# Experts of a mixture layer on one core: up and gate of the next group ahead of a group's down-projection

## The chip, the core and the metric

The kernel runs on one core of a Trainium2 chip. The metric is the time of one execution on the device in microseconds (us). The core has TensorE (PE in the profile; PEld is its weight load), VectorE (DVE), ScalarE (ACT), GpSimd (POOL) and SyncE (SP), which here issues all the loads. Each engine runs its own list of instructions in order; they wait for each other on semaphores.

## The reference, cut to what matters

A layer of normalised blocks over 4096 positions of width 256: a feed-forward, a scanned convolution, a feed-forward, a slot mixture, an attention and the slot mixture again. The slot mixture is the part that counts here. Sixteen learned slot queries pool the sequence, each of the sixteen slots goes through an expert of its own, and the sequence attends to the slots:

```python
o = q + _mha(q, x, x, d_Wq, d_bq, d_Wk, d_bk, d_Wv, d_bv, d_Wo, d_bo)       # pool: 16 slots of width 256
os = o.reshape(Bx, E, S, D)                                                 # E = 16 experts, one slot each
h = _layernorm(os, ...)
u = silu(einsum('besd,edf->besf', h, e_W1) + e_b1)                          # F = 1024
g = silu(einsum('besd,edf->besf', h, e_Wg) + e_bg)
y = einsum('besf,efd->besd', u * g, e_W2) + e_b2
o = o + y.reshape(Bx, NS, D)
out = _mha(x, o, o, c_Wq, c_bq, c_Wk, c_bk, c_Wv, c_bv, c_Wo, c_bo)         # the sequence attends to the slots
```

Every expert has 256 x 1024 weights for up, as many for gate and 1024 x 256 for down, all in float32 and each used for one row.

## The kernel before

The program is a row of stages: feed-forward, scan layer, feed-forward, slot mixture (`slots(0)`), attention, slot mixture again (`slots(1)`). A stage is one block, and a block begins when all engines have left the one ahead. `slots(inst)` is `pool_pairs`, `experts` and `cross`. Only `experts`, and the loads that it shares with `pool_pairs`, are touched.

**Groups and units.** The sixteen experts are taken in four groups (`GROUPS`) of four, j = 0 to 3, which lie side by side in PE's columns. A group's weights are six units of 2 MB: two halves of W1 (up), two of Wg (gate), two of W2 (down), so 24 units (`UNITS`) a stage. They go through `ring`, six slots (`RING`) of 128 x 4096 float32.

**Loads.** `unit_loads` (lines 649 to 663) runs on SP. Unit u goes to slot u % 6. From the seventh unit on, SP first waits until enough units are used: `unit_used` is raised by PE as it finishes with a unit, in PE's order. `pool_pairs` issues the first six units; `experts` issues the others and behind them the read of `y16`.

**PE in `experts`** (lines 925 to 967), for each group: up, two units of 16 matmuls into PSUM banks 0 and 1 (line 940, m = 0); gate, two units into banks 2 and 3 (m = 1); after each of the two PE waits for its own matmuls and raises `u_up` or `g_up`. Then "picks" (line 954): 16 matmuls of four columns, which turn the saved rows of up and gate into columns in bank 4. Then down (line 962): two units of 16 matmuls with one weight column each, into bank 5 or 6. The profile counts each of these float32 matmuls as two records: 32 a block for up, gate and picks, 32 for a unit of down.

**The other engines.** VectorE copies up from PSUM into `ug` (line 1039, `u_saved`), adds the bias to the picked columns (1041, `biased`), multiplies silu(u) by silu(g) (1045, `gated16`, for which PE's down waits) and saves the row of y of the group before (`save_y`, 1030). ScalarE copies gate into `ug` (899, `g_saved`) and applies silu (901). When y of the last group is saved, SP gathers it (889), and the stage goes on with a short chain of small matmuls to the cross attention.

Of the kernel before, what the change touches and what calls it, by code (L numbers as in the profile page):

```python
# [15 lines left out]
KD = D // P  # L16
TILES = T // P
CH = 512
NCH = T // CH
TPC = CH // P  # L20
F = 1024
# [7 lines left out]
GROUPS = 4  # L29
RING = 6  # L30
UNITS = 6 * GROUPS
# [69 lines left out]
def program(nc, A, out, ctx):  # L101
# [9 lines left out]
    def sem(name):  # L111
        if name not in sems:
            sems[name] = ctx.enter_context(nc.semaphore(name))
        return sems[name]
# [24 lines left out]
    ps = ctx.enter_context(nc.psum_tensor("ps", [P, 8, CH], f32))  # L139
# [494 lines left out]
    def slots(inst):  # L634
        n8 = inst * NCH
        first = inst == 0
        with ExitStack() as s3:
# [9 lines left out]
            experts(inst, ring, zs, rsum, xq, xb, xm)  # L647
            cross(inst, n8, nbuf, nT, xq, xb, xm)

    def unit_loads(sp, inst, ring, units):  # L650

        for u in units:
            g, kind, half = u // 6, u // 2 % 3, u % 2
            use = inst * 4 * 6 + u
            if use >= RING:
                sp.wait_ge(sem("unit_used"), use - RING + 1)
            dst = ring[:, u % RING, :]
            if kind < 2:
                src = A[("e_W1", "e_Wg")[kind]].rearrange("(j g) (k p) f -> g k p j f", g=GROUPS, p=P)[g, half]
                sp.dma_start(dst.rearrange("p (j f) -> p j f", j=4), src).then_inc(sem(f"unit_loaded{u % RING}"), 16)  # L660
            else:
                src = A["e_W2"].rearrange("(j g) (h p c) d -> g h p j (c d)", g=GROUPS, h=2, c=4)[g, half]
                sp.dma_start(dst.rearrange("p (j f) -> p j f", j=4), src).then_inc(sem(f"unit_loaded{u % RING}"), 16)
# [195 lines left out]
    def experts(inst, ring, zs, rsum, xq, xb, xm):  # L859

        W = dW
        with ExitStack() as s5:
# [8 lines left out]
            hT = sb("e_hT", [P, KD, 32], stack=s5)  # L871
            ug = sb("ug", [P, 2, F], stack=s5)
# [8 lines left out]
            a0, p0, v0, g0 = inst * 2, inst * 6, inst * 9, inst * GROUPS  # L881
            with nc.Block() as block:
# [8 lines left out]
                @block.scalar  # L891
                def _(act):
                    act.wait_ge(sem("o_var"), inst + 1)
                    nc.scalar.activation(r16[:, :], m16[:, 1:2], ACT.Sqrt, bias=eps[0:E, :]).then_inc(sem("o_root"), 1)
                    act.preload_act_table(ACT.Silu)
                    for g in range(GROUPS):
                        act.wait_ge(sem("g_up"), g0 + g + 1)
                        act.wait_ge(sem("picked"), g0 + g)
                        nc.scalar.activation(ug[:, 1, :], ps[:, 2:4, :].rearrange("p b c -> p (b c)"), ACT.Copy).then_inc(sem("g_saved"), 1)
                        act.wait_ge(sem("biased"), g0 + g + 1)  # L900
                        nc.scalar.activation(ua[:, :, :, :], ua[:, :, :, :], ACT.Silu).then_inc(sem("silu_done"), 1)

                @block.tensor
                def _(pe):

                    for c in range(2):
                        for k in range(KD):
                            i = nc.tensor.matmul(ps[:, 0, c * D:(c + 1) * D], zs[:, k, c * P:(c + 1) * P], W["d_Wv"][:, k, :],
                                                 start=(k == 0), stop=(k == KD - 1))
                    i.then_inc(sem("slot_pe"), 1)  # L910
                    pe.wait_ge(sem("slot_dve"), v0 + 1)
                    for c in range(KD):
                        for k in range(2):
                            i = nc.tensor.matmul(ps[:, 1, c * E:(c + 1) * E], rm[:, k, c * P:(c + 1) * P], slotsel[:, :],
                                                 start=(k == 0), stop=(k == 1))
                    i.then_inc(sem("slot_pe"), 1)
                    pe.wait_ge(sem("slot_dve"), v0 + 2)
                    for k in range(KD):
                        i = nc.tensor.matmul(ps[0:E, 2, 0:D], aT[:, k, :], W["d_Wo"][:, k, :], start=(k == 0), stop=(k == KD - 1))
                    i.then_inc(sem("slot_pe"), 1)  # L920
                    pe.wait_ge(sem("slot_dve"), v0 + 3)
                    for k in range(KD):
                        i = nc.tensor.transpose(ps[:, 7, k * E:(k + 1) * E], h16[:, k * P:(k + 1) * P], ident[0:E, 0:E])
                    i.then_inc(sem("slot_pe"), 1)
                    pe.wait_ge(sem("slot_dve"), v0 + 4)
                    u = 0

                    def arrived():
                        before = inst * ((UNITS - u % RING + RING - 1) // RING)
                        pe.wait_ge(sem(f"unit_loaded{u % RING}"), 16 * (before + u // RING + 1))  # L930

                    for g in range(GROUPS):
                        for m in range(2):
                            if g or inst:
                                pe.wait_ge(sem(("u_saved", "g_saved")[m]), g0 + g)
                            for k in range(KD):
                                arrived()
                                for b in range(2):
                                    for j in range(4):
                                        i = nc.tensor.matmul(ps[32 * j:32 * j + 32, 2 * m + b, :], hT[:, k, :],  # L940
                                                             ring[:, u % RING, j * F + b * CH:j * F + (b + 1) * CH],
                                                             start=(k == 0), stop=(k == KD - 1))
                                if k == 0:
                                    i.then_inc(sem("unit_used"), 1)
                                u += 1
                            i.then_inc(sem("unit_used"), 1)
                            pe.wait_ge(sem("unit_used"), inst * UNITS + u)
                            pe.sem_inc(sem(("u_up", "g_up")[m]), 1)
                        pe.wait_ge(sem("u_saved"), g0 + g + 1)
                        pe.wait_ge(sem("g_saved"), g0 + g + 1)  # L950
                        for m in range(2):
                            for f in range(KF):
                                at = (f // 4) * CH + f % 4
                                i = nc.tensor.matmul(ps[:, 4, (m * KF + f) * 4:(m * KF + f + 1) * 4],
                                                     ug[:, m, at:at + 4 * (P - 1) + 1:4], pick[:, g, :], start=True, stop=True)
                        i.then_inc(sem("picked"), 1)
                        pe.wait_ge(sem("gated16"), g0 + g + 1)
                        for half in range(2):
                            arrived()
                            for c in range(4):  # L960
                                for j in range(4):
                                    i = nc.tensor.matmul(ps[32 * j:32 * j + 1, 5 + g // 2, (g % 2) * D:(g % 2 + 1) * D],
                                                         ac[:, 4 * half + c, j:j + 1],
                                                         ring[:, u % RING, j * F + c * D:j * F + (c + 1) * D],
                                                         start=(half + c == 0), stop=(half + c == 4))
                            i.then_inc(sem("unit_used"), 1)
                            u += 1
                    pe.wait_ge(sem("slot_dve"), v0 + 5)
                    for k in range(KD):
                        i = nc.tensor.transpose(ps[:, 7, k * E:(k + 1) * E], o16[:, k * P:(k + 1) * P], ident[0:E, 0:E])  # L970
# [22 lines left out]
                def _(dve):  # L993
# [31 lines left out]
                    nc.vector.tensor_copy(hT[:, :, 0:E], hp)  # L1025
                    nc.vector.tensor_copy(hT[:, :, E:2 * E], hp).then_inc(sem("slot_dve"), 1)
                    def save_y(g):
                        dve.wait_ge(sem("unit_used"), inst * UNITS + 6 * (g + 1))
                        for j in range(4):
                            i = nc.vector.tensor_copy(ys[32 * j:32 * j + 1, g * D:(g + 1) * D],  # L1030
                                                      ps[32 * j:32 * j + 1, 5 + g // 2, (g % 2) * D:(g % 2 + 1) * D])
                        return i

                    for g in range(GROUPS):
                        if g:
                            save_y(g - 1)
                        dve.wait_ge(sem("u_up"), g0 + g + 1)
                        dve.wait_ge(sem("picked"), g0 + g)
                        nc.vector.tensor_copy(ug[:, 0, :], ps[:, 0:2, :].rearrange("p b c -> p (b c)")).then_inc(sem("u_saved"), 1)
                        dve.wait_ge(sem("picked"), g0 + g + 1)  # L1040
                        nc.vector.tensor_tensor(ua[:, :, :, :].rearrange("p m f j -> p m (f j)"),
                                                ps[:, 4, 0:2 * KF * 4].rearrange("p (m x) -> p m x", m=2),
                                                eb[:, :, g, :, :].rearrange("p m f j -> p m (f j)"), ALU.add).then_inc(sem("biased"), 1)
                        dve.wait_ge(sem("silu_done"), g0 + g + 1)
                        nc.vector.tensor_tensor(ac[:, :, :], ua[:, 0, :, :], ua[:, 1, :, :], ALU.mult).then_inc(sem("gated16"), 1)
                    save_y(GROUPS - 1).then_inc(sem("y_rows"), 1)
# [804 lines left out]
```

## Time and profile before

| What | Value |
| --- | --- |
| time, median of 3 runs | 4259.91 us (4258.1 to 4259.97) |
| the profiled execution: time, span | 4259.39 us, 4257.6 us |
| busy, share of the span | PE 92%, DVE 79%, ACT 59%, POOL 8% |
| mean granted clock of TensorE | 0.944 |
| moved by DMA | 187.62 MB, mean 44 GB/s |
| first run of the experts' groups | 807.50 us (first matmul of up) to 915.60 us (end of the last down) |
| second run of the experts' groups | 4020.47 us to 4127.22 us |

The profile is one execution. A line of the timeline is: start, duration, engine, line of the kernel, operation, out<-in, shape, count, and in brackets how long the engine stood idle before and for what. A line of the windows gives, for a stretch, the busy time of each engine with its instructions, then TensorE's granted clock (1 is 2.4 GHz, 0.5 is 1.2 GHz), the busy share of the DMA engines and the bytes moved per time.

### The profile page before, as it was taken

The numbers are of one execution on the slowest core, as the hardware profiler recorded it, in microseconds if no ns is written. First come the engines' busy times: TensorE is split into PE (matmuls) and PEld (weight loads), VectorE is DVE, ScalarE is ACT, GpSimd is POOL, SyncE is SP. The second block draws the span as 40 slices with busy tenths as digits, with TensorE's granted clock in tenths as the row PEclk, the third lists the DMA queues.
The fourth block names the chain that finished last, engine by engine and source line by source line (L and its number), as shares of the span: only waits on it lengthen the run. The fifth ranks groups of instructions, "written<-read, shape, count | busy, mean of one in ns | idle before, by whom it ended". The sixth has DMA issues, their size and how long they took to land. (4 is left out here: it accounts for less than half of the span.)

```text
span 4257.6 us, 76504 instructions
## 1 busy us (share of the span) xinstructions
PE 3917.1 (92%) x25948; PEld 1544.1 (36%) x25948; DVE 3355.8 (79%) x5748; ACT 2494.4 (59%) x4666; POOL 349.6 (8%) x401
## 2 busy tenths in 40 slices
PE   8985798878869999999999999999999999998878
PEld 5643465546412222222222222222222222224546
DVE  3248553327989999999999999999999999973416
ACT  1243112202315888888888888888888888885202
POOL 0013310000550000000000000000000000000001
PEclk9997899878958999999999999999999999999879
DMA  3000003350321101101001011011011011002271
GB/s 95 0 0 0 0 0 118 149 208 22 118 52 23 28 9 27 25 11 27 19 17 27 10 26 27 5 31 27 5 30 28 5 27 31 5 9 85 112 282 40
DMA packets 85534, 187.62 MB, mean 44 GB/s; under 512 B 20472, under 2 KB 45592, under 8 KB 82248
## 3 DMA queue, kind: packets, MB, share of 16 engines
q1 hardware_dynamic: 85320, 184.35, 14.3%
q8 instruction: 185, 3.03, 0.3%
q14 instruction: 29, 0.24, 0.0%
HBM read 162.39 MB, written 17.04 MB: 42 GB/s over the span
## 5 line engine op out<-in xcount | busy, mean ns | idle before, releaser
L1733 DVE TENSOR_REDUCE mp<-ps 128x1 f32<-128x512 f32 x4096 | 2539.8, 683 | 48.6 <-PE ps L1619 31.9
L1538 ACT ACTIVATE pb<-ps 128x512 f32<-128x512 f32 x4096 | 2113.1, 604 | 547.8 <-PE ps L1684 547.6
L1619 PE MATMUL ps<-k_high,q_high 64*128 64x512 bf16 x4096 | 1438.3, 388 | 46.1 <-DMA k_high<-qk_parts 35.0
L1684 PE MATMUL ps<-q_high,k_high 64*128 64x512 bf16 x4096 | 1312.5, 379 | 0.0
L1679 PE MATMUL ps<-q_rest,k_rest 35*128 35x512 bf16 x4096 | 1225.4, 380 | 0.0
L1639 PE MATMUL ps<-pb,vst 128*32 128x512 f32 x8200 | 1092.4, 605 | 0.7 <-ACT pb L1538 0.7
L1679 PEld LDWEIGHTS ps<-q_rest,k_rest 35*128 35x128 bf16 x4096 | 305.2, 93 | 990.2 <-ACT pb L1538 839.0
L1619 PEld LDWEIGHTS ps<-k_high,q_high 64*128 64x128 bf16 x4096 | 383.6, 94 | 647.8 <-DVE mp L1733 494.6
L1684 PEld LDWEIGHTS ps<-q_high,k_high 64*128 64x128 bf16 x4096 | 383.1, 95 | 100.0 <-issue 0.3
L243 ACT ACTIVATE hT<-ps,b 128x512 f32<-128x512 f32 x128 | 87.9, 687 | 312.0 <-PE ps L267 312.0
L1639 PEld LDWEIGHTS ps<-pb,vst 128*32 128x32 f32 x8200 | 161.4, 108 | 236.3 <-ACT pb L1538 197.6
L267 PE MATMUL ps<-nT,w 128*128 128x512 f32 x512 | 227.3, 603 | 6.4 <-DVE nT L349 6.4
L275 PE MATMUL ps<-w,hT 128*128 128x256 f32 x1024 | 224.8, 380 | 0.0
L275 PEld LDWEIGHTS ps<-w,hT 128*128 128x128 f32 x1024 | 193.3, 190 | 27.2
L366 DVE SCALAR_TENSOR_TENSOR X<-ps,X 128x1024 f32 x16 | 19.6, 1225 | 185.8 <-PE ps L275 185.8
L267 PEld LDWEIGHTS ps<-nT,w 128*128 128x128 f32 x512 | 99.0, 194 | 125.6 <-issue 124.8
L1562 POOL TENSOR_TENSOR osb<-osb,invb 128x512 f32<-128x512 f32 x32 | 40.7, 1273 | 978.3 <-DMA invb<-inverse_sums 978.3
L349 DVE COPY nT<-ps 128x1024 f32<-128x1024 f32 x18 | 22.0, 1221 | 91.7 <-PE ps L156 91.7
L1124 POOL TENSOR_TENSOR X<-X,bo_half 128x1024 f32 x16 | 37.6, 2348 | 672.9 <-DVE s_nbuf L148 371.2
L156 PE MATMUL ps<-ident,nbuf 128*128 128x128 f32 x216 | 33.9, 308 | 60.8 <-DVE nbuf L148 59.7
L164 DVE BATCH_NORM_STATS2 st<-X 128x6 f32 (+1 forms) x200 | 70.2, 413 | 13.6 <-DVEq L70 12.8
L1558 POOL COPY vst<-V 128x128 f32 (+1 forms) x64 | 18.5, 292 | 753.0 <-PE ps L1639 752.9
(307 smaller groups left out, 2668.7 us busy)
## 6 DMA issues: line engine op xcount, KB each, us to landing
ring<-in_e_W SPq DMA_DIRECT2D x16, 2048.0 KB, 18.2
ring_again<-in_e_W SPq DMA_DIRECT2D x16, 2048.0 KB, 19.2
ring<-in_e_Wg SPq DMA_DIRECT2D x8, 2048.0 KB, 22.9
k_high<-qk_parts SPq DMA_DIRECT2D x64, 256.0 KB, 4.2
ring_again<-in_e_Wg SPq DMA_DIRECT2D x8, 2048.0 KB, 22.6
qk_parts<-part SPq DMA_DIRECT2D x32, 384.0 KB, 2.6
k_rest<-qk_parts SPq DMA_DIRECT2D x64, 128.0 KB, 6.0
invb<-inverse_sums SPq DMA_DIRECT2D x32, 256.0 KB
```

Of the source, the lines that this page charges most:

```text
L164: i = nc.vector.bn_stats(st6[:, t, :], src[:, ds(chunk * TPC + t, 1), :])
L243: nc.scalar.activation(hT[:, f, :], ps[:, 2 + f % 4, :], ACT.Relu, bias=b1[:, f:f + 1]).then_inc(sem("relu_done"), 1)
L267: i = nc.tensor.matmul(ps[:, 2 + f % 4, :], w1[:, k, f * P:(f + 1) * P], nT[:, par, k, :], start=(k == 0), stop=(k == KD - 1))
L275: i = nc.tensor.matmul(ps[:, 6 + t // 2, (t % 2) * D:(t % 2 + 1) * D], hT[:, f, t * P:(t + 1) * P], w2[:, f, :], start=(f == 0), stop=(f = ...
L1124: nc.gpsimd.tensor_tensor(xc, xc, bo_half[:, None, :].to_broadcast([P, TPC, D]), ALU.add).then_inc(sem("xbias_added"), 1)
L1538: nc.scalar.activation(pb[:, (4 * kt + j) % PRING, :], ps[:, SC + j, :], ACT.Exp).then_inc(sem("exp_done"), 1)
L1562: nc.gpsimd.tensor_tensor(osb[:, :], osb[:, :], invb[:, :], ALU.mult).then_inc(sem("out_normed"), 1)
L1619: nc.tensor.matmul(ps[:, bank(slot), :], q_high[rows, b, block:block + P], k_high[rows, b, c:c + CH], start=True, stop=True).then_inc(sem( ...
L1639: i = nc.tensor.matmul(ps[32 * j:32 * j + 32, AV, :], vst[:, kt, :], pb[:, (4 * kt + j) % PRING, :], start=(kt == 0), stop=(kt == KT - 1))
L1679: nc.tensor.matmul(ps[:, SC + j, :], k_rest[r:r + LOW_ROWS, b, keys], q_rest[r:r + LOW_ROWS, b, queries], start=True, stop=False)
L1684: nc.tensor.matmul(ps[:, SC + j, :], k_high[r:r + ROW_TILE, b, keys], q_high[r:r + ROW_TILE, b, queries], start=False, stop=True).then_inc ...
L1733: nc.vector.tensor_reduce(mp[:, tile, c:c + 1], ps[:, MB + (k + phase) % MRING, :], AX.X, ALU.max).then_inc(sem("slot_used"), 1)
```

## The change

The units get a new order, the same for PE and for the loads: up 0, gate 0, then for each next group up, gate and behind them the down units of the group before, and at the end the last down. On PE the body of the loop is cut into `up(g, m)`, `picks(g)` and `down(g)`, and runs as up 0, gate 0, then for each g: up g+1, picks g, gate g+1, down g. The semaphores `u_up` and `g_up` go, with PE's wait for its own matmuls after each block; VectorE and ScalarE wait on `unit_used` instead. VectorE copies up of g+1 between the bias and the product of g. Bytes, matmuls, tiles, banks and the ring stay.

```diff
+    def unit_order():
+        order = [(0, 0), (0, 1)]
+        for g in range(1, GROUPS):
+            order += [(g, 0), (g, 1), (g - 1, 2)]
+        order.append((GROUPS - 1, 2))
+        return [(g, kind, half) for g, kind in order for half in range(2)]
+    ORDER_OF_UNITS = unit_order()
+    def units_until(g, kind):
+        return ORDER_OF_UNITS.index((g, kind, 1)) + 1
     def unit_loads(sp, inst, ring, units):
         for u in units:
-            g, kind, half = u // 6, u // 2 % 3, u % 2
+            g, kind, half = ORDER_OF_UNITS[u]
...
-                        act.wait_ge(sem("g_up"), g0 + g + 1)
+                        act.wait_ge(sem("unit_used"), inst * UNITS + units_until(g, 1))
                         act.wait_ge(sem("picked"), g0 + g)
...
-                            pe.wait_ge(sem("unit_used"), inst * UNITS + u)
-                            pe.sem_inc(sem(("u_up", "g_up")[m]), 1)
+                    def picks(g):
                         pe.wait_ge(sem("u_saved"), g0 + g + 1)
                         pe.wait_ge(sem("g_saved"), g0 + g + 1)
...
+                    def down(g):
+                        nonlocal u
                         pe.wait_ge(sem("gated16"), g0 + g + 1)
...
+                    up(0, 0)
+                    up(0, 1)
+                    for g in range(GROUPS):
+                        if g + 1 < GROUPS:
+                            up(g + 1, 0)
+                        picks(g)
+                        if g + 1 < GROUPS:
+                            up(g + 1, 1)
+                        down(g)
...
-                        dve.wait_ge(sem("unit_used"), inst * UNITS + 6 * (g + 1))
+                        dve.wait_ge(sem("unit_used"), inst * UNITS + units_until(g, 2))
...
+                    def save_up(g):
+                        dve.wait_ge(sem("unit_used"), inst * UNITS + units_until(g, 0))
+                        dve.wait_ge(sem("picked"), g0 + g)
+                        nc.vector.tensor_copy(ug[:, 0, :], ps[:, 0:2, :].rearrange("p b c -> p (b c)")).then_inc(sem("u_saved"), 1)
+                    save_up(0)
                     for g in range(GROUPS):
                         if g:
                             save_y(g - 1)
-                        dve.wait_ge(sem("u_up"), g0 + g + 1)
-                        dve.wait_ge(sem("picked"), g0 + g)
-                        nc.vector.tensor_copy(ug[:, 0, :], ps[:, 0:2, :].rearrange("p b c -> p (b c)")).then_inc(sem("u_saved"), 1)
                         dve.wait_ge(sem("picked"), g0 + g + 1)
...
+                        if g + 1 < GROUPS:
+                            save_up(g + 1)
                         dve.wait_ge(sem("silu_done"), g0 + g + 1)
```

## Rows read from the trace of the kernel before

**Rows 1.** The page: 40 slices of the span, DMA busy tenths and rate
```profile
DMA  3000003350321101101001011011011011002271
GB/s 95 0 0 0 0 0 118 149 208 22 118 52 23 28 9 27 25 11 27 19 17 27 10 26 27 5 31 27 5 30 28 5 27 31 5 9 85 112 282 40
```
**Rows 2.** Windows across the first run; last three columns: granted clock, DMA share, GB/s
```profile
core 0: us, PE busy (x) PEld busy (x) DVE busy (x) ACT busy (x) POOL busy (x), PEclk, DMA share, GB/s
...
813.00:823.00 10.00, 8.49 (x57) 5.93 (x53) 1.23 (x1) 1.02 (x1) 0.00 (x0) 0.93 0.98 392
823.00:833.00 10.00, 9.17 (x81) 5.02 (x84) 0.47 (x3) 0.26 (x1) 0.00 (x0) 0.55 1.03 410
...
863.00:873.00 10.00, 5.56 (x28) 2.59 (x25) 0.00 (x0) 1.02 (x1) 0.00 (x0) 0.82 1.02 409
...
903.00:906.00 3.00, 3.00 (x15) 3.00 (x14) 0.00 (x0) 0.00 (x0) 0.00 (x0) 0.60 0.80 321
```
**Rows 3.** Windows across the second run
```profile
4026.00:4036.00 10.00, 8.68 (x55) 6.17 (x51) 0.93 (x1) 1.02 (x1) 0.00 (x0) 0.88 1.02 403
...
4106.00:4116.00 10.00, 6.84 (x41) 3.63 (x33) 0.00 (x0) 1.02 (x1) 0.00 (x0) 0.84 1.03 408
```
**Rows 4.** Timeline of SP's queue, first run: when the loads were issued
```profile
811.20 2.31 SPq L660 DMA_DIRECT2D ring<-in_e_W  x2
815.24 2.08 SPq L660 DMA_DIRECT2D ring<-in_e_Wg  x2
830.30 3.00 SPq L663 DMA_DIRECT2D ring<-in_e_W  x2
```
**Rows 5.** Waits of PE, 807 to 917 us: total, times, longest
```profile
PE ps L940 <- DMA ring<-in_e_Wg: 10.7, 4, 3.3
PE ps L954 <- ACT ug L899: 5.3, 4, 1.3
...
PE ps L962 <- DVE ac L1045: 3.3, 4, 0.8
PE ps L940 <- PE ps L940: 0.5, 2, 0.3
```
**Rows 6.** Timeline of PE at the end of the first run
```profile
891.85 1.92 PE L940 MATMUL ps<-ring,e_hT 128*32 128x512 f32 x16 [3.28 <-DMA ring<-in_e_Wg]
...
896.86 3.55 PE L940 MATMUL ps<-ring,e_hT 128*32 128x512 f32 x16 [3.09 <-DMA ring<-in_e_Wg]
...
901.75 7.60 PE L954 MATMUL ps<-pick,ug 128*128 128x4 f32 x32 [1.34 <-ACT ug L899]
...
910.18 5.42 PE L962 MATMUL ps<-ring,ac 128*1 128x256 f32 x64 [0.83 <-DVE ac L1045]
```
**Rows 7.** Timeline of PE at the end of the second run
```profile
4109.80 1.92 PE L940 MATMUL ps<-ring_again,e_hT_again 128*32 128x512 f32 x16 [1.84 <-DMA ring_again<-in_e_Wg]
4113.05 7.60 PE L954 MATMUL ps<-pick,ug_again 128*128 128x4 f32 x32 [1.33 <-ACT ug_again L899]
4121.48 5.74 PE L962 MATMUL ps<-ring_again,ac_again 128*1 128x256 f32 x64 [0.83 <-DVE ac_again L1045]
```
**Rows 8.** Timeline of the first group: copy of up, gate block, saving of y
```profile
813.24 1.23 DVE L1039 COPY ug<-ps 128x1024 f32<-128x1024 f32 x1 [5.80 <-PEq L948]
813.26 3.64 PE L940 MATMUL ps<-ring,e_hT 128*32 128x512 f32 x32 [0.19 <-PE ps L940]
...
832.94 1.72 DVE L1030 COPY ys<-ps 1x256 f32<-1x256 f32 x4 [6.35 <-PE ps L962]
```
**Rows 9.** Windows inside two down-projections, columns as in rows 2
```profile
850.00:855.00 5.00, 4.97 (x48) 1.73 (x52) 0.00 (x0) 0.00 (x0) 0.00 (x0) 0.50 1.03 411
...
914.00:916.00 2.00, 1.60 (x32) 0.48 (x24) 0.32 (x1) 0.00 (x0) 0.00 (x0) 1.00 0.03 8
```
**Rows 10.** Timeline: the longest of the eight down-projections
```profile
850.03 6.47 PE L962 MATMUL ps<-ring,ac 128*1 128x256 f32 x64 [0.83 <-DVE ac L1045]
```
**Rows 11.** Window of the preload in the pool stage, columns as in rows 2
```profile
700.00:710.00 10.00, 6.18 (x28) 5.21 (x27) 5.16 (x15) 1.02 (x1) 0.00 (x0) 0.67 1.02 413
```

More of the change, by code:

```diff
@@ L928, in arrived, with up @@
                     def arrived():
[L929 to L945, printed above, removed]
+                        earlier = inst * ((UNITS - u % RING + RING - 1) // RING)
+                        pe.wait_ge(sem(f"unit_loaded{u % RING}"), 16 * (earlier + u // RING + 1))
+                    def up(g, m):
+                        nonlocal u
+                        if g or inst:
+                            pe.wait_ge(sem(("u_saved", "g_saved")[m]), g0 + g)
+                        for k in range(KD):
+                            arrived()
+                            for b in range(2):
+                                for j in range(4):
+                                    i = nc.tensor.matmul(ps[32 * j:32 * j + 32, 2 * m + b, :], hT[:, k, :],
+                                                         ring[:, u % RING, j * F + b * CH:j * F + (b + 1) * CH],
+                                                         start=(k == 0), stop=(k == KD - 1))
                             i.then_inc(sem("unit_used"), 1)
-                            pe.wait_ge(sem("unit_used"), inst * UNITS + u)
-                            pe.sem_inc(sem(("u_up", "g_up")[m]), 1)
+                            u += 1
+                    def picks(g):
                         pe.wait_ge(sem("u_saved"), g0 + g + 1)
@@ L956, in _ @@
                         i.then_inc(sem("picked"), 1)
+                    def down(g):
+                        nonlocal u
                         pe.wait_ge(sem("gated16"), g0 + g + 1)
```

## The prediction

> **What bounds the kernel now.** I read the page's slices first: PE is busy 92% of the span, but in two of the 40 slices the DMA row stands at its highest, 5 and 7 tenths, with 208 and 282 GB/s [rows 1]. There lie the two runs of the experts stage, some 110 us each, and only they contain the lines of the diff that take part (the preload is the one exception, below). So I read windows of 10 us across each of them. From 813 to 903 us no window moves less than 392 GB/s, and the eight from 823 on stand at 408 to 410 whether PE works 9.2 us of 10 or 5.6 [rows 2]; the second run repeats it from 4026 (403) to 4116 (408) [rows 3]. The ring has six slots of 2 MB, so of 24 units six are there beforehand and 18 must pass in the stage: 18 x 2.097 MB = 37.7 MB, at 409 GB/s 92.3 us, 5.13 us a unit. From the rates in the windows the stream of the first run ends at 903 + 321 x 3 / 409 = 905.4 us, and 92.3 us before that, at 813.1, it began: 2 us after the release of the first slot let SP issue the seventh load at 811.20 [rows 4]. **There is no gap in it.** PE waits are there too (for the gate's copy by ScalarE 5.3 us, for the gate product 3.3 us, for Wg 10.7 us per run [rows 5]), but a PE wait that a busy stream covers is worth nothing: it ends, and PE waits for a load instead. What the stage can still lose is what lies before the first release and after the last landings.
>
> **The end of the stage now.** The last unit of Wg in the first run lets PE start at 896.86. Then the rest is serial: 16 matmuls 3.55 us, the copy by ScalarE, picks of group 3 from 901.75 for 7.60 us, bias, silu and product, and the down-projection from 910.18 for 5.42 us, to 915.60 [rows 6]. That last Wg unit is the 22nd of the stream. The 23rd and 24th, W2 of group 3, follow at some 5.0 us each (891.85 to 896.86 is the distance of two neighbours): they are there by about 906.9, before they are asked for. In the second run PE starts on the 22nd at 4109.80, picks begin at 4113.05, the down-projection at 4121.48, ending 4127.22 [rows 7].
>
> **The change, part by part.** *Loads' order.* The bytes, the number of loads, the ring and the rule of release stay; W2 of group g moves behind W1 and Wg of group g+1. Loads and use have the same order, so slot after slot is released as before. The seventh load still waits for the first unit of W1 of group 0: 811.20 again, at no change. The six units preloaded are now W1, Wg of group 0 and W1 of group 1 instead of W2, of the same size, fetched under the pool stage. Price of this part: 0, as long as the queue never runs dry. I follow that: units 0 to 3 are released by 817 as now [rows 4]; units 4 and 5 now by the up-projection of group 1, one block of 3.64 us later [rows 8], at about 820.6 instead of in the down-projection at 830.30 and after. Six loads are then queued, enough from 813 to 843.9. The next release comes after picks of group 0 (7.60) and gate matmuls (3.6), at about 832, where 842 would do for 2 us from issue to first data: **10 us in hand**, against 1 us now (four loads queued by 817 last to 833.6, and the next is issued at 830.30). Later PE holds one unit with five queued behind it, 25 us of transfer, and its longest stretch without a release is the 7.6 us of picks.
>
> *PE's order.* Nothing is computed more or less. Up of group g+1 moves ahead of picks of g, gate of g+1 ahead of down of g. That hides the ScalarE copy and the gate chain for groups 0 to 2. All this time goes into waits for loads, so it is worth 0. The wait-and-increment after each block on PE goes too (0.5 us in all between up and gate [rows 5]): covered likewise. If the stream did not cover these, they would be worth 9.1 us per run.
>
> *Waits on the other engines.* VectorE now copies up of g+1 (1.23 us [rows 8]) between bias and product of g. Queued behind it is the product, for which PE's down of g waits; but PE has the gate block of g+1, at least 1.92 us x 2, in front of that. Group 3 has no such copy. The saving of y of g-1 (1.7 us [rows 8]) stands ahead of the bias of g, as before, and ends under the 7.6 us of picks. ScalarE copies gate of g+1 after silu of g; picks of g+1 are a down and an up block away. SP has only the read of y behind its loads, which waits for the last rows anyway. All of it 0. If the cover were gone, the added copy would cost 1.2 us in each of three groups.
>
> *The tail.* Here the order matters. The last entries are up 3, picks 2, gate 3, down 2, then picks 3 and down 3; in the stream Wg of group 3 comes 19th and 20th of 24 and **the 22nd unit is now the second half of W2 of group 2**. So after the same landing at 896.86 PE does half a down-projection (32 of its 64 records), then picks at once, since the copies were made long before. How long this half takes depends on the clock: 48 records took 4.97 us at a granted clock of 0.50, 32 took 1.60 at 1.00 [rows 9]; so 3.3 or 1.6 us. No row shows a down-projection that waits for its weights, so I keep both ends and take the middle, 2.45. Then picks start sooner by 4.89 - 2.45 = 2.4 us (1.6 to 3.3) in the first run and 3.25 - 2.45 = 0.8 us (-0.05 to 1.65) in the second, where the block on the 22nd unit already ran in 1.92 us. The last two units are present, so the gate chain (0.83) and down 3 follow as now. The eight downs of the trace took from 5.4 us, as the last of the first run (5.42 [rows 6]), to 6.47 [rows 10]; the two last ones were short, 5.42 and 5.74. I take the middle, 5.94, so 0.7 us is given back in all (between 0.4 gained and 1.8 lost). Sum: 2.4 + 0.8 - 0.7 = **2.5 us**, against the profiled run of 4259.39 (its span 4257.6 and 1.8 around it; 0.5 below the median of the runs): 4256.9. Ends: 4254.1 to 4259.6.
>
> **A rule weighed.** Behind the same wait of 3.1 to 3.3 us the 16 matmuls took 1.92 us at 891.85 and 3.55 us at 896.86 [rows 6], so both levels occur with waits between landings. The Trainium skill, "TensorE: Matmul & The Clock Gate", section "Why this matters for your kernels", warns of a loop in which every burst of matmuls waits for a DMA, because PE then runs at the lower clock. This order makes such a loop of every unit; by that rule the half down and down 3 would both run at 1.2 GHz, which is the second rival; this case's trace agrees in the one block and not in the other.
>
> **Rivals.** (1) *PE is the bound after all* and all its inner waits fall away: 5.3 + 3.3 + 0.5 = 9.1 us per run, 18.2 in all, 4241. The waits speak for it; the even 408 to 410 GB/s against it. Chance 0.04. (2) *The lower clock eats the tail*: the half down 3.3 and down 3 at 6.6 us (64 records at 4.97 / 48). First run 4.89 + 5.42 - 9.9 = 0.4 gained, second 3.25 + 5.74 - 9.9 = 0.9 lost: 4259.9, with the scatter up to 4260.8. Chance 0.14. (3) *The other side, the stream runs dry*: between the release of units 4 and 5 and that of unit 6, since the picks now stand between two blocks that release. It costs what the release comes later than 842, once or per group; the kernel is slower than before from 2.5 us of gaps, by more than 0.2% from 11 us. With gaps of 12 us: 4269. The 10 us in hand speak against it. Chance 0.03. (4) *A deeper queue streams faster*: six loads instead of four wait. With six queued the preload ran at 413 GB/s [rows 11], so the rows give 1% at best, 1.8 us in both runs, within my range; to pass 0.2% beside the tail, 6 of the two streams' 185 us must go, for which the rate must reach 423, 4250. No window here comes near it. Chance 0.02. The Trainium skill, "DMA: Bandwidth & Descriptors", section "Bandwidth", names 435 GB/s as the ceiling of the ports; at that rate the estimate is 5.5 us less per run, 4246. No run here shows that rate. (5) *The last chain hangs on the 24th unit alone*: 906.9 plus half a down, 908.5 to 910.2, and 4121.4 to 4123.1 in the second: 9.5 to 12.9 us gained, 4248. For that picks 3 must run before down 2, and PE's order has them behind it. Chance 0.03.
>
> **How the numbers follow.** The forecast has 0.74. A change of this kernel's time can be told from none at about 0.2%, 8.5 us, so the forecast and rival 2 are both "same": 0.88; faster 0.09 (rivals 1, 4 and 5), slower 0.03. The range from 4253.5 to 4260.8 holds forecast and rival 2 with the 1.9 us between the runs shown.
>
> **What would show it.** Right: windows of the stage at 408 to 411 GB/s without a hole and the stream over about 92 us after the first release; the waits of picks for the ScalarE copy gone, and PE's waits for loads grown by about as much; picks of group 3 directly behind the second half of down 2, 1.6 to 3.3 us after a landing; the stage 0 to 3 us shorter. Wrong: a window in the middle under 400 GB/s, PE waiting for no load in groups 2 and 3, or down 3 waiting for its own weights.

## The result and the profile after

| What | Before | After |
| --- | --- | --- |
| median of 16 runs each | 4258.5 us (4257.02 to 4259.97) | 4250.14 us (4245.05 to 4259.56) |
| the profiled execution: time, span | 4259.39, 4257.6 us | 4248.29, 4246.5 us |
| experts, first run: first up to end of last down | 807.50 to 915.60: 108.1 us | 806.88 to 911.73: 104.9 us |
| experts, second run | 4020.47 to 4127.22: 106.7 us | 4011.70 to 4117.02: 105.3 us |
| from the first stage's end to the second's start | 3104.9 us | 3100.0 us |
| behind the second stage | 130.4 us | 129.5 us |

The ratio is 0.9983 [0.9975, 0.999]: a gain of 8.4 us at the medians where 2.5 were forecast, and a time 3.4 us under the range. The spread grew as well: before, 16 runs lie within 2.95 us, after within 14.5, and four of them (4257.32 to 4259.56) are as long as before. Of the 11.1 us between the two profiles 4.7 lie in the experts and **4.9 in the stretch between them, in which the change touches nothing but the order of the preload**; 0.6 and 0.9 lie ahead and behind.

Windows across the first experts stage, columns as in rows 2:

```profile
813.00:823.00 10.00, 10.00 (x76) 5.30 (x69) 0.77 (x1) 1.02 (x1) 0.00 (x0) 1.00 1.01 401
823.00:833.00 10.00, 10.00 (x61) 5.46 (x65) 1.45 (x3) 0.51 (x2) 0.00 (x0) 0.66 1.01 406
833.00:843.00 10.00, 5.23 (x76) 1.63 (x68) 1.68 (x4) 0.78 (x1) 0.00 (x0) 1.00 1.03 410
...
893.00:903.00 10.00, 8.96 (x90) 6.41 (x82) 1.68 (x4) 1.02 (x1) 0.00 (x0) 1.00 1.02 408
903.00:906.00 3.00, 2.61 (x12) 2.52 (x11) 0.23 (x1) 0.09 (x1) 0.00 (x0) 0.50 0.64 255
```

The stream has no hole: 401 to 410 GB/s in every window, and an end at 903 + 255 x 3 / 409 = 904.9 us, where it was 905.4; the first up-projection began 0.6 us sooner. The new order moves no load faster. SP's queue (timeline, first run) shows why it stays full:

```profile
810.58 2.33 SPq L673 DMA_DIRECT2D ring<-in_e_Wg  x2
814.25 2.08 SPq L676 DMA_DIRECT2D ring<-in_e_W  x2
817.69 2.43 SPq L673 DMA_DIRECT2D ring<-in_e_W  x2
830.52 6.10 SPq L673 DMA_DIRECT2D ring<-in_e_Wg  x2
```

Six loads are issued by 820.1 (820.6 was forecast) and the next at 830.52 (832 forecast). PE's waits in that stage, to be held against rows 5:

```profile
PE ps L953 <- DMA ring<-in_e_W: 12.8, 4, 3.3
...
PE ps L976 <- DMA ring<-in_e_W: 2.5, 3, 1.1
PE ps L976 <- DVE ac L1074: 0.8, 1, 0.8
```

ScalarE's copy is gone as a wait (5.3 us), and the wait for the product stands once instead of four times. The waits for loads grew from 10.7 to 15.3 us (12.8 and 2.5). In all 19.8 us of waits in rows 5 became 16.1; the 3.7 us between them are about what the stage is shorter by (3.2). The end of the stage, timeline of PE, first run and then second:

```profile
896.14 1.91 PE L976 MATMUL ps<-ring,ac 128*1 128x256 f32 x32 [1.04 <-DMA ring<-in_e_W]
897.98 7.63 PE L965 MATMUL ps<-pick,ug 128*128 128x4 f32 x32
906.44 5.29 PE L976 MATMUL ps<-ring,ac 128*1 128x256 f32 x64 [0.83 <-DVE ac L1074]
...
4101.61 1.91 PE L976 MATMUL ps<-ring_again,ac_again 128*1 128x256 f32 x32 [1.32 <-DMA ring_again<-in_e_W]
4103.45 7.63 PE L965 MATMUL ps<-pick,ug_again 128*128 128x4 f32 x32
4111.91 5.11 PE L976 MATMUL ps<-ring_again,ac_again 128*1 128x256 f32 x64 [0.83 <-DVE ac_again L1074]
```

Half a down waits for the 22nd unit, takes 1.91 us, and picks follow directly: from landing to picks 1.84 us where it was 4.89 [rows 6]. So in this profile the tail does what the prediction said. The other part is in the cross stage, where PE computes the attention scores of four groups of positions (a block of four records each), waits 2.72 us for VectorE's `pr`, and computes the next four. Before, timeline and a window of that place (first run):

```profile
956.50 0.28 PE L1167 MATMUL ps<-xb,ones 3*128 3x256 bf16 x1
959.50 2.05 PE L1166 MATMUL ps<-xq,s_nT 128*128 128x256 f32 x4 [2.72 <-DVE pr L1213]
...
968.67 1.09 PE L1177 MATMUL ps<-ident,pr 128*128 128x128 f32 x8
```
```profile
959.50:969.00 9.50, 9.50 (x23) 5.39 (x24) 4.05 (x7) 0.94 (x1) 2.35 (x1) 0.53 0.00 0
```

And after:

```profile
952.55 0.28 PE L1196 MATMUL ps<-xb,ones 3*128 3x256 bf16 x1
955.55 1.10 PE L1195 MATMUL ps<-xq,s_nT 128*128 128x256 f32 x4 [2.72 <-DVE pr L1242]
...
960.61 1.09 PE L1206 MATMUL ps<-ident,pr 128*128 128x128 f32 x8
```
```profile
955.50:961.00 5.50, 5.45 (x24) 3.47 (x25) 4.10 (x7) 0.99 (x1) 1.14 (x1) 1.00 0.00 0
```

The same instructions behind the same wait of 2.72 us: before, the granted clock behind it is 0.53 and a block takes 2.05 us; after, it is 1.00 and a block takes 1.10. From the end of the wait to the transposes of `pr` it is 9.17 us and 5.06: **4.1 us shorter**. In the second cross stage the clock falls in both profiles.

### The profile page after: what moved, and what is told of

The parts are those of the page before. It is cut to its first block and busy times, and to the rows that moved or that the text cites. A ratio compares the mean times of both kernels' runs of the same rounds, so it can differ in the third digit from the quotient of the medians.

```text
span 4246.5 us, 76488 instructions
## 1 busy us (share of the span) xinstructions
PE 3916.0 (92%) x25948; PEld 1541.4 (36%) x25948; DVE 3352.9 (79%) x5748; ACT 2494.4 (59%) x4666; POOL 349.6 (8%) x401
## 5 line engine op out<-in xcount | busy, mean ns | idle before, releaser
L148 DVE TENSOR_SCALAR nbuf<-X,mv,rstd 128x256 f32 (+1 forms) x112 | 73.7, 720 | 7.4 <-DVE rstd L309 3.7
```

The lines of the kernel that those rows point to most:

```text
L148: last = nc.vector.tensor_scalar(dst[:, t:t + 1, :], src[:, ds(k, 1), :], m[:, ds(k, 1), 0:1], r[:, ds(k, 1)], ALU.subtract, ALU.mult)
```

## The experiments

Theory A: the stream bounds the stage, the tail gives 2 to 4 us, and the rest comes from the first cross stage, where TensorE's clock falls or not with the time at which the stage starts. Rival B: the experts alone give it all. All medians below stand beside those of the kernel before on the same chip, and ratios are to it.

**e1, the kernel before with its clock held in both cross stages.** Eight extra matmuls, whose result nobody reads, fill the wait for `pr`:

```diff
 def step(n, par, tail):
+    if isinstance(n, int) and n == 0:
+        for r in range(8):
+            nc.tensor.matmul(ps[:, 6, 0:D], ident[:, :], xm[:, 0, :], start=True, stop=True)
     if not tail:
         score(n + 2, par)
```

> The kernel before, with eight extra 128x256 matmuls of PE at the start of the cross stage's first step, in the 2.72 us in which PE waits for VectorE; their result is never read. They do the work of no other instruction and leave the rest as it is. In the profile of before the four score blocks behind that wait ran at a granted clock of 0.50 (2.05 us each), in the profile of the changed kernel at 1.00 (1.10 us each), from the same wait. Theory A (the clock in the cross stage, which the change only moves in time, gave some 4 us of the profiled 11.1): the score blocks run in 1.1 us each, the first cross stage is 4 us shorter, about 4254 against 4258.5. Theory B (the whole gain comes from the new order inside the experts): nothing is gained here, 4258 to 4259.

Measured: 4252.02 us against 4259.16, ratio 0.9984 [0.9975, 0.9993]. The timeline of PE:

```profile
956.07 3.72 PE L1173 MATMUL ps<-xm,ident 128*128 128x256 f32 x16
959.62 1.03 PE L1166 MATMUL ps<-xq,s_nT 128*128 128x256 f32 x4
```

The stretch between the experts stages lost 4.4 us and the part behind the second 3.7, with the experts at 108.2 and 107.9. So the price of the fall is real and some 4 us a stage; with the loads' and PE's order untouched, filling the wait in both cross stages brings 7.1 us at the medians, nearly what the whole change brought with the fall gone from one of them. B falls.

**e2, the changed kernel with the same eight matmuls.**

> The changed kernel with the same eight extra matmuls in the cross stage. Theory A: with the cross stage's clock held up in both, the order is worth only what the two experts stages show in the profiles, 3.3 + 1.4 = 4.7 us: about 4249, that is 4.7 us less than the same edit of the kernel before, and the runs spread less than the 14 us of the changed kernel. Theory B: 8.4 us less than the same edit of before, 4250 against 4258.5.

Measured: 4248.84 us, ratio 0.9972 [0.9962, 0.9982]. With the clock held in both kernels the change is worth 3.2 us, near the 2.5 forecast (the intervals of the two overlap, so the size is not sharp). The spread stayed, 4243.88 to 4254.22: not all of it comes from the wait that is filled. The profiled execution, the slowest of the nine, shows the dear end of the tail:

```profile
897.29 3.52 PE L976 MATMUL ps<-ring,ac 128*1 128x256 f32 x32 [2.84 <-DMA ring<-in_e_W]
900.74 7.63 PE L965 MATMUL ps<-pick,ug 128*128 128x4 f32 x32
909.20 6.22 PE L976 MATMUL ps<-ring,ac 128*1 128x256 f32 x64 [0.83 <-DVE ac L1074]
```

Half a down 3.52 us and the last down 6.22, as in the prediction's second rival; the stages took 107.7 and 107.3 us.

**e3 and e4, a seventh slot of the ring**, before and after. The slot lies on buffers that idle in the experts stage and is loaded when that stage starts.

```diff
-RING = 6
+RING = 7
...
-nbuf = sb("s_nbuf", [P, 2, TPC, D], stack=s3)
+nbuf = slots7[:, RING - 1, 0:2 * F].rearrange("p (a t d) -> p a t d", a=2, t=TPC)
...
-unit_loads(sp, inst, ring, range(RING))
+unit_loads(sp, inst, ring, range(AHEAD_UNITS))   # 6; the experts issue the other 18
```

> The kernel before with a ring of seven slots; the seventh lies on the two buffers of normalised rows and their transposes, which are idle in the experts stage, so it is filled right at that stage's start, 13 us before the first slot comes free. Order and matmuls are those of before. Theory A (the stream of loads bounds the stage): one unit of 5.13 us less has to pass behind the first release, in each of two stages: 10.3 us less, 4248, give or take the 4 us of the cross stage's clock. Rival (PE's own chain of waits bounds the stage): no change, 4258.

Measured: 4244.2 us, ratio 0.9966 [0.9952, 0.9979]. The stages took 101.8 and 101.5 us. The loads begin ahead of the first up-projection instead of behind it (SP's queue):

```profile
798.34 13.47 SPq L662 DMA_DIRECT2D ring<-in_e_W  x2
813.58 2.46 SPq L662 DMA_DIRECT2D ring<-in_e_Wg  x2
```

A stage that shrinks by 6.3 and 5.2 us when its stream starts earlier, with PE's order as it was, is bound by the stream.

> The changed kernel with the same seventh slot. Theory A: again 10.3 us less than without it, 4240, give or take the 4 us of the cross stage's clock. If the new order had made PE the bound, no change against the changed kernel, 4250.

Measured: 4243.86 us, ratio 0.9961 [0.9948, 0.9975]. By the profile the stages are 3.9 and 3.6 us shorter than in the changed kernel, less than e3 gained, and the clock falls again in the first cross stage: the stretch between is 3104.5 us, 4.5 more, which gives over half of the 7.5 back. The stream itself gained as much as in e3: counted from the first up-projection, PE starts on the 22nd unit of the first stage 4.7 us sooner here and 4.6 in e3. The rest is the speed of PE behind it: in e3 the block on that unit took 1.92 us instead of 3.55, here the last down took 6.13 instead of 5.29.

**e5 and e6, the kernel before with the first cross stage a little later**: one or three additions on VectorE, whose results nobody reads (0.41 us for one), ahead of the copy that lets the cross stage begin.

```diff
+nc.vector.tensor_tensor(y16[:, :], o16[:, :], o16[:, :], ALU.add)
 nc.vector.tensor_copy(xm[:, :, :], ps[:, 3, :]...).then_inc(sem("slot_dve"), 1)
```

> The kernel before with one more instruction of VectorE, an addition of 16x256 (0.41 us in the profile of before), just ahead of the last copy of the experts stage, so that the cross stage starts 0.4 us later, in both runs; its result is not read. Theory A (the time of the cross stage depends on the moment at which it starts, since the granted clock falls in one of its waits or does not): the time does not move by +0.8; where the clock no longer falls in the 2.72 us wait, a cross stage loses 4 us, so between 4251 and 4260. Rival (the cross stage costs the same wherever it starts): 4259.1 + 0.8 = 4259.9.

> As the run with one more addition, but three of them, 1.2 us later in each run. Theory A: not +2.5; 4253 to 4262, and the profile shows in which wait the clock falls. Rival: 4259.1 + 2.5 = 4261.6.

Measured: 4261.88 us, ratio 1.0005 [0.9996, 1.0014], and 4261.55, ratio 1.0003 [0.9994, 1.0012]. Neither profile has a start without the fall; the stretches between are 3107.3 and 3103.5 us. In e6 the fall ends after two of the four blocks (2.02 and 1.69 us, then 1.13). Both medians lie nearer the rival's value. Inconclusive for A: two delays that miss don't show that none would do. The single executions are not all alike: four of e6's eleven lie at 4256.05 to 4257.96 us, two of e5's at 4255.19 and 4256.65, and of the 21 of the kernel before on this chip two took 4250.58 and 4253.98. So the kernel before also has short executions; what is missing in them no profile shows.

**e7 and e8, half of each later load**: the 18 units behind the first six carry half their bytes, so parts of the weights are not those of the reference. Both kinds of load have the lines below.

```diff
+if u >= RING:
+    to, src = to[:, :, 0:F // 2], src[:, :, 0:F // 2]
```

> The kernel before, where each of the 18 loads behind the preload fetches only the first half of each row of its unit (1 MB instead of 2); the matmuls read the rest of the slot as it was left by the unit before, so the experts' result is not the reference's. Matmuls and waits are the same. Theory A (the stream bounds the stage): with 46 us of loads the stage is bound by PE instead, one group every 23.5 us as the first two of the profile: the stages end some 12 and 10 us sooner, about 4237. If PE were the bound already: 4259.

> The changed kernel with the same halved loads (again not the reference's result). Theory A: now that PE is the bound, the order is worth what it was made for, PE's waits of 1.3 + 0.8 us and more in three groups of each run, 14 to 18 us less than the kernel before with the halved loads, about 4221. If the order were worth no more than in the real kernel: 3 to 8 less than that.

Measured: 4231.98 us, ratio 0.9938 [0.9923, 0.9954], and 4211.59, ratio 0.9889 [0.9874, 0.9904]. Timeline of PE in the second group of e7, then timeline and windows of e8:

```profile
840.23 7.60 PE L960 MATMUL ps<-pick,ug 128*128 128x4 f32 x32 [1.32 <-ACT ug L905]
848.66 6.47 PE L968 MATMUL ps<-ring,ac 128*1 128x256 f32 x64 [0.83 <-DVE ac L1051]
```
```profile
840.29 7.63 PE L971 MATMUL ps<-pick,ug 128*128 128x4 f32 x32
847.85 5.98 PE L959 MATMUL ps<-ring,e_hT 128*32 128x512 f32 x32
853.66 3.63 PE L982 MATMUL ps<-ring,ac 128*1 128x256 f32 x64
```
```profile
840.00:850.00 10.00, 10.00 (x48) 8.14 (x48) 1.45 (x3) 0.26 (x1) 0.00 (x0) 0.79 1.01 368
850.00:860.00 10.00, 10.00 (x116) 3.18 (x112) 1.68 (x4) 1.02 (x1) 0.00 (x0) 0.87 0.83 250
```

With half the bytes in the stream PE is the bound in e8, and then the new order is worth 20.4 us: 10.0 and 10.2 a stage by the profiles, a little more than the 9.1 us of waits, which is the prediction's first rival (18.2 in all). PE is busy 10 of 10 us in both windows of e8. So the pipelining works; with whole loads the stream hides it. That the same change brings 20.4 us here and a few there is the plainest measure of what bounds the stage.

**e9, the changed kernel again**, for a second profile.

> The changed kernel as it is, for a second profile beside the others of this chip. Theory A (the order is worth 0 to 5 us in the two experts stages, by the clock at the second half of the third group's down-projection and at the last one; the rest of the gain, when there, is the cross stage's 2.72 us wait without a fall of the clock): whatever this execution shows, its distance to 4258.5 is the sum of these two, in steps: experts 104.5 to 107.5 us each, the stretch between them 3100.3 without the fall or 3104 to 3105 with it. Rival (something else in the stretch between the stages is faster for the new order): 3100 to 3101 between the stages with the fall in the wait.

Measured: 4247.52 us, ratio 0.9976 [0.9966, 0.9986]. The tail and the cross stage come out as in the first profile:

```profile
896.67 1.91 PE L976 MATMUL ps<-ring,ac 128*1 128x256 f32 x32 [1.13 <-DMA ring<-in_e_W]
...
955.98 1.10 PE L1195 MATMUL ps<-xq,s_nT 128*128 128x256 f32 x4 [2.72 <-DVE pr L1242]
```

The stretch between is 3.1 us shorter still (3096.9 us). Some of it seems to lie at the start of the attention stage, where the granted clock from 1035 to 1053 us is 0.62 against 0.53 in the first profile; to no line was it traced.

**e10, two places held at once**: six matmuls in the cross stage's wait, four ahead of the second half of down 2 (the latter shown).

```diff
+if g == GROUPS - 2 and half:
+    for r in range(4):
+        nc.tensor.matmul(ps[:, 7, 0:D], ident[:, :], zeros[...], start=True, stop=True)
 arrived()
```

> The changed kernel with six extra matmuls in the cross stage's wait and four more in front of the second half of the third group's down-projection, where PE waits for a load; none of their results is read. Theory A: the clock no longer falls there, so the half takes 1.9 us instead of 1.9 or 3.5; the experts stages end at 104 to 105.5 us in nearly all executions, the median falls to 4245 to 4248 and the runs spread over less than the 10 us that they had with the cross stage's clock alone held up. Rival (the spread has another source): median and spread as there, 4249 and 10 us.

Measured: 4252.47 us, ratio 0.9984 [0.9975, 0.9993]: a miss. The spread did shrink, to 4.9 us, and in the profile, its fastest execution, half a down took 1.91 us:

```profile
897.03 1.91 PE L979 MATMUL ps<-ring,ac 128*1 128x256 f32 x32
898.87 7.63 PE L965 MATMUL ps<-pick,ug 128*128 128x4 f32 x32
907.33 6.51 PE L979 MATMUL ps<-ring,ac 128*1 128x256 f32 x64 [0.83 <-DVE ac L1077]
```

But the load had landed by the time the extra matmuls ended (no wait stands ahead of 897.03), and the last down now takes 6.51 us instead of 5.29. In the two profiles of the changed kernel half a down had been at 1.91 us without help, so beside them the four matmuls only cost. Whether they also moved the fall into the last down was not tried: e13 has such a down (6.57) without them.

**e11, picks of group 3 ahead of down 2**, so that only downs stand behind the last landing. `ac` has two buffers, y of group 3 a bank of its own; of the edit PE's part is shown.

```diff
-    down(g)
+    if g < GROUPS - 2:
+        down(g)
+down(GROUPS - 2)
+down(GROUPS - 1)
```

> The changed kernel with the picks of the last group ahead of the third group's down-projection too; for this the gated products have two buffers and the last group's rows of y a PSUM bank of their own. Theory A (what is left of the stage is the chain behind the 22nd unit): picks then run while the last units of W2 are on their way, and the stage ends half a down-projection after the 24th unit: 1.5 to 3.5 us sooner in each run, 4245 at the median (give or take 4 for the cross stage's clock). Rival (the gate chain or the clock takes it back): 4250.

Measured: 4249.88 us, ratio 0.9979 [0.997, 0.9988]. The stages are only 0.4 and 0.7 us shorter than in the changed kernel's first profile, since both downs now run in one block of 9.16 us behind the picks:

```profile
893.63 7.60 PE L965 MATMUL ps<-pick,ug 128*128 128x4 f32 x32 [1.25 <-ACT ug L912]
901.16 9.16 PE L976 MATMUL ps<-ring,ac 128*1 128x256 f32 x128
```

Rival 5 of the prediction gave this order 9.5 to 12.9 us against the kernel before, by reckoning half a down behind the last unit; against that kernel the stages are 3.7 and 2.1 us shorter, of which this step brought 1.1. The clock falls in the first cross stage (stretch between 3103.9 us).

**e12, the parts together**: changed order, e11, the seventh slot, six matmuls in the cross stage's wait.

> All together: the changed kernel with the picks of the last group ahead, the seventh slot, and six extra matmuls in the cross stage's wait. Theory A: 4.5 us per run for the slot, 1.5 to 3.5 for the picks, 4 us per run for the cross stage's clock: 4230 to 4236, below the kernel before and the changed one.

Measured: 4229.3 us (4226.09 to 4231.55) against 4258.44, ratio 0.993 [0.9916, 0.9943]. The stages take 97.7 and 97.2 us, and the score blocks behind the waits of both cross stages stand at 1.10 to 1.13 us. It is faster than both kernels: 18.2 us less than the changed one on the same chip.

**e13 and e14, the changed kernel with the first cross stage later**, by the additions of e5 and e6. Here the clock has something to lose.

> The changed kernel with the one extra addition of VectorE (0.4 us) at the end of each experts stage. Theory A (half of the changed kernel's gain is that its cross stage happens to start at a moment at which the clock does not fall in the 2.72 us wait): 0.8 us of delay either leaves that moment (then 4 us and more are lost in an execution, 4252 and up) or not (4248.3); in the profile, 3104 to 3105 us between the stages go with a fall, 3097 to 3101 with none. Rival (the stretch behind the stage costs the same whenever it starts): 4247.5 to 4250.1 of the two sessions, plus 0.8.

> The changed kernel with three such additions, 1.2 us in each stage. Theory A: the delay costs more than its own 2.5 us, 4253 to 4258, with the falls back in the profile. Rival: 4250 to 4252.6.

Measured: e13 4255.73 us, ratio 0.9988 [0.9979, 0.9998]; e14 4251.39, ratio 0.9985 [0.9976, 0.9994]. In e13's first cross stage the blocks run at 1.10 us behind the wait ahead, fall to 2.07, and come back late; in e14 three of the four blocks behind the 2.72 us wait run slowly (2.04 to 2.08 us):

```profile
949.69 2.07 PE L1196 MATMUL ps<-xq,s_nT 128*128 128x256 f32 x4
...
959.42 1.54 PE L1196 MATMUL ps<-xq,s_nT 128*128 128x256 f32 x4 [2.72 <-DVE pr L1243]
```
```profile
958.31 2.04 PE L1198 MATMUL ps<-xq,s_nT 128*128 128x256 f32 x4 [2.72 <-DVE pr L1245]
```

The stretches between are 3103.4 and 3103.3 us, against 3100.0 and 3096.9 in the two profiles without additions; the additions themselves are 0.4 and 1.2 us of that. So in these profiles a start later by 0.4 or 1.2 us has the fall, with the experts' code as it is. That the delay made it is not shown: e4, e8 and e11 have the fall without one. The medians don't decide either: e13 lies 5.6 us over the changed kernel's median, as A said, e14 only 1.3, as the rival said, and against the kernel before on its own chip each, the intervals of all three overlap. In e14's profile the second cross stage escaped the fall that it has in the first two profiles of the changed kernel. The medians do not rise evenly with the delay.

**All profiles together.** Of the sixteen profiles of this case ten have slow blocks behind the 2.72 us wait of the first cross stage, and there the stretch between the experts stages takes 3103.3 to 3107.3 us. Six have none there (after, e9, and e1, e2, e10 and e12, which fill the wait), and the stretch takes 3096.9 to 3101.0. Among the ten, the old and the new order take the same where no delay was added: 3103.7 to 3104.9 us (before, e3, e7) and 3103.8 to 3104.5 (e4, e8, e11). So the stretch is shorter by the absence of the fall, and not by the new order as such.

## Why the prediction missed

**The stream bounds the stage: right.** No hole; 94.3 us lie between the first issue (810.58) and the last landing (904.9), of which 18 units at 409 GB/s fill 92.3; and e3, e7 and e8 show it from three sides. The waits inside were worth nothing here, as forecast, and 20.4 us in e8, where the stream doesn't cover them.

**The queue: right.** 10 us in hand was the forecast, and the thirteenth load was issued 1.5 us sooner than worked out (830.52). Rivals 3 and 4 did not come.

**PE's waits for loads growing by about as much as the others lose: half.** They grew by 4.6 us, where 9.1 were named. Two things were left out: 0.8 us of the 9.1 stay as a wait for the product, in the last group, and about 3.7 us go without a new wait in their place, which is about what the stage is shorter by.

**The tail: right in its mechanism, and within its ends in size.** 2.5 us (ends -0.3 to 5.3) was the sum. Over four profiles with the experts' order of before (before, e1, e5, e6) the two stages take 108.1 and 107.8 us on average; over five with the new one (after, e2, e9, e13, e14) 105.5 and 106.4, so 4.0 us. The term taken in the middle, half a down at 2.45 us, came out at 1.91 (eight of ten stages) or at 3.27 and 3.52 (e2), not between. The last down took from 4.96 to 6.57 us (both in e13), 5.64 on average where the old order has 5.57, so some 0.1 us a stage was given back and not 0.7 in all. The Trainium skill, "TensorE: Matmul & The Clock Gate", section "Why this matters for your kernels", warns of bursts that each wait for a DMA; the trace agrees in e2 (half a down 3.52 behind a wait of 2.84, down 3 6.22) and not in the first profile after (1.91 behind 1.04, then 5.29). The length of the wait doesn't decide it alone: in e14's second stage half a down took 1.91 us behind a wait of 3.12. So the second rival came in single profiles and not as a rule.

**The step that failed: the sum ended where the stage ends.** It reckoned the tail's gain "against the profiled run of 4259.39" and so put the change of all time behind the stage at nothing, without a reason; and the range carried over "the 1.9 us between the runs shown". The changed kernel's time depends on whether TensorE's clock falls in code that nobody touched: 4.1 us in the first cross stage by the two profiles, 4.4 and 3.7 us when it is held in both stages of the kernel before (e1). Of the 11.1 us between the profiles the experts hold 4.7 and this place 4.1; by an estimate from these numbers the median would have been 4254.2 with the fall, inside the range. The rows showed that such falls exist, in the downs [rows 9]; the prediction looked for them in the experts alone and not behind the 2.72 us wait of the next stage.

The Trainium skill, "TensorE: Matmul & The Clock Gate", section "What's actually happening", puts the cost of such ramps under 1% of a typical kernel and calls them variable from run to run. The measurements agree on both, and 0.1% for one such place (4.1 us) is still as much as the tail brought in both stages.

**What stays open.** Why the first cross stage escapes the fall in the two profiles of the changed kernel: the profiles of e13 and e14 would fit the start, but in e4, e8 and e11 the clock falls without a delay. Which start decides it, if any does, was not settled, and the medians agree only in part. Nor is the spread of 14.5 us laid to places; a cross stage in which the clock falls in some executions would be 4.1 us of it, half a down 1.6, a last down 1.6. The four long executions lie 7 us and more above the median, more than one such fall.

## What to carry to other kernels

A stage with a gapless stream of loads pays nothing for waits of PE that go under the stream; here only its end gained, 4.0 us in two stages. Ask first what starts the stream earlier (e3: one more slot, 15 us). A change of a few microseconds also moves the start of all that follows, and the code there may not take the same time again, so the sum needs a term, and the range some width, for each place behind it where PE waits and may lose its clock; one run of the old kernel with the clock held there (e1) tells the price.

## What the runs showed of the hardware

The same code behind the same 2.72 us wait ran at a granted clock of 0.53 or 1.00, a difference of 4.1 us; what decides between the two is not shown. The picks, 32 records of four columns, keep PE issuing for 7.6 us, and a down that follows them behind 0.83 us of wait took 6.47 us in e7; behind a gate block, with no wait between, the same 64 records took 3.63 us in e8.
